# Routing of a mixture of experts: one-hot comparisons made tile by tile, with the token's number multiplied in

## The edit

The wide comparisons go. For each tile VectorE makes the low one-hot with a per-token scalar, and the high one-hot with comparison and product in one instruction; `high` and `low` are f32 instead of f16, and each instruction signals for itself. ScalarE no longer scales. The shared expert's last unit stands ahead of the table on TensorE, and its clip and product stand among the comparisons. GpSimd fetches two blocks before the barrier, and two behind it.

```diff
--- before.py
+++ after.py
@@ -1106,7 +1106,7 @@
     UNITS = T // 512
     CLIPS = {2: 0, 7: 1, 11: 2, 18: 3, 24: 4}
     HIDDEN = {4: 0, 9: 1, 14: 2, 21: 3, 26: 4}
-    BEFORE_RANKS, BEFORE_TABLE = 3, 7
+    BEFORE_RANKS = 3
     with ExitStack() as ctx:
         ph = Phase(nc, ctx, "r0")
         psR = ph.ps("psR", [P, 2, NT, E])
@@ -1133,19 +1133,20 @@
         slot_f = ph.sb("slot_f", [P, 2, NT])
         high_i = ph.sb("high_i", [P, 2, NT], I32)
         low_i = ph.sb("low_i", [P, 2, NT], I32)
-        high = ph.sb("high", [P, 2, NT], F16)
-        low = ph.sb("low", [P, 2, NT], F16)
+        high = ph.sb("high", [P, 2, NT])
+        low = ph.sb("low", [P, 2, NT])
         at_low = g.rows[:].bitcast(F16).rearrange("p t (k c) -> p t k c", k=2)
         at_high = ph.sb("at_high", [P, 2, NT, MOE_BLOCKS], F16)
         token_f = ph.sb("token_f", [P, MOE_BLOCKS])
         late = ph.sb("late", [P, MOE_BLOCKS, E])
         expert_f = ph.sb("expert_f", [P, MOE_BLOCKS])
         expert_c = ph.sb("expert_c", [P, MOE_BLOCKS])
-        (top_ready, ranks_done, halves_ready, low_done, high_done, table_done, table_kept, in_done, gate_in, clipped, silu_done,
+        (top_ready, ranks_done, halves_ready, table_done, table_kept, in_done, gate_in, clipped, silu_done,
          hid_done, y_done, x_done) = (ph.sem(name) for name in (
-            "top_ready ranks_done halves_ready low_done high_done table_done table_kept in_done gate_in clipped silu_done "
+            "top_ready ranks_done halves_ready table_done table_kept in_done gate_in clipped silu_done "
             "hid_done y_done x_done").split())
-        scaled = [ph.sem(f"scaled{k}") for k in range(2)]
+        low_done = [ph.sem(f"low_done{k}") for k in range(2)]
+        high_done = [ph.sem(f"high_done{k}") for k in range(2)]
         route = Routing(ph, g, "rt", g.logits)
         block = ctx.enter_context(nc.Block())
 
@@ -1174,9 +1175,9 @@
                     shared_out(n - 1)
 
             def table(k):
-                pe.wait_ge(low_done, k + 1)
                 for t in range(NT):
-                    pe.wait_ge(scaled[k], t + 1)
+                    pe.wait_ge(low_done[k], t + 1)
+                    pe.wait_ge(high_done[k], t + 1)
                     mm = pe.matmul(psI[:, 0:MOE_BLOCKS], at_low[:, t, k, :], at_high[:, k, t, :],
                                    start=(k == 0 and t == 0), stop=(k == 1 and t == NT - 1))
                 if k == 1:
@@ -1187,11 +1188,10 @@
             pe.wait_ge(top_ready, 1)
             pe.matmul(psR[:, 0, :, :], g.before_mask[:], top_sum[:], start=True, stop=True)
             pe.matmul(psR[:, 1, :, :], g.ones_bf[:], top_sum[:], start=True, stop=True).then_inc(ranks_done, 1)
-            for n in range(BEFORE_RANKS, BEFORE_TABLE):
+            for n in range(BEFORE_RANKS, UNITS):
                 shared(n)
             table(0)
             table(1)
-            shared(UNITS - 1)
             shared_out(UNITS - 1)
 
         @block.scalar
@@ -1206,33 +1206,18 @@
                 act.wait_ge(y_done, n + 1)
                 nc.scalar.copy(g.x[:, 4 * n:4 * n + 4, :], psY[:]).then_inc(x_done, 1)
 
-            def scale(k, first, last):
-                act.wait_ge(high_done, k + 1)
-                for t in range(first, last):
-                    nc.scalar.activation(at_high[:, k, t, :], at_high[:, k, t, :], ACT.Copy, scale=g.token[:, t:t + 1]).then_inc(scaled[k], 1)
-
-            for n in range(5):
+            for n in range(UNITS):
                 silu(n)
                 if n:
                     keep_x(n - 1)
-            scale(0, 0, 6)
-            silu(5)
-            keep_x(4)
-            scale(0, 6, NT)
-            scale(1, 0, 8)
-            silu(6)
-            keep_x(5)
-            scale(1, 8, NT)
             route.exponent(act)
-            silu(7)
-            keep_x(6)
-            keep_x(7)
+            keep_x(UNITS - 1)
             act.wait_ge(x_done, UNITS)
 
         @block.gpsimd
         def _(pool):
             pool.wait_ge(table_kept, 1)
-            for n in range(4):
+            for n in range(2):
                 ring.fetch(n)
 
         @block.vector
@@ -1292,22 +1277,25 @@
             v.tensor_copy(low[:], low_i[:]).then_inc(halves_ready, 1)
             dve.wait_ge(halves_ready, 2)
 
-            def compare_high(k):
-                v.tensor_tensor(at_high[:, k, :, :], g.count16[:, 0:MOE_BLOCKS].unsqueeze(1).to_broadcast([P, NT, MOE_BLOCKS]),
-                                high[:, k, :].unsqueeze(2).to_broadcast([P, NT, MOE_BLOCKS]), ALU.is_equal).then_inc(high_done, 1)
-
-            def compare_low(k):
-                v.tensor_tensor(at_low[:, :, k, :], g.count16[:].unsqueeze(1).to_broadcast([P, NT, P]),
-                                low[:, k, :].unsqueeze(2).to_broadcast([P, NT, P]), ALU.is_equal).then_inc(low_done, 1)
-
-            compare_high(0)
+            def compare(k, first, last):
+                for t in range(first, last):
+                    v.tensor_scalar(at_low[:, t, k, :], g.count16[:], low[:, k, t:t + 1], None, ALU.is_equal).then_inc(low_done[k], 1)
+                    v.tensor_scalar(at_high[:, k, t, :], g.count16[:, 0:MOE_BLOCKS], high[:, k, t:t + 1], g.token[:, t:t + 1],
+                                    ALU.is_equal, ALU.mult).then_inc(high_done[k], 1)
+
+            compare(0, 0, 12)
             clip_gate(5)
-            compare_high(1)
+            compare(0, 12, 24)
             multiply(5)
-            compare_low(0)
+            compare(0, 24, NT)
             clip_gate(6)
-            compare_low(1)
+            compare(1, 0, 8)
             multiply(6)
+            compare(1, 8, 18)
+            clip_gate(7)
+            compare(1, 18, 28)
+            multiply(7)
+            compare(1, 28, NT)
             then(v.tensor_tensor(late[:], g.block_index[:].unsqueeze(2).to_broadcast([P, MOE_BLOCKS, E]),
                                  ends[:].unsqueeze(1).to_broadcast([P, MOE_BLOCKS, E]), ALU.is_ge))
             then(v.tensor_reduce(expert_f[:], late[:], AX.X, ALU.add))
@@ -1317,8 +1305,6 @@
             then(v.tensor_scalar(token_f[:], psI[:, 0:MOE_BLOCKS], float(MIDDLE), None, ALU.add))
             v.tensor_copy(g.source[:], token_f[:]).then_inc(table_kept, 1)
             route.weigh(dve, g.weight)
-            clip_gate(7)
-            multiply(7)
 
 
 class Ring:
@@ -1377,8 +1363,9 @@
         @block.gpsimd
         def _(pool):
 
-            for n in range(4, N):
-                pool.wait_ge(turned, n - 3)
+            for n in range(2, N):
+                if n >= 4:
+                    pool.wait_ge(turned, n - 3)
                 ring.fetch(n)
 
         @block.sync
```

## What the kernel has to compute

```python
logits = xn @ router_w
probs = jax.nn.softmax(logits, axis=-1)
topv, topi = jax.lax.top_k(probs, 2)
topv = topv / jnp.sum(topv, axis=-1, keepdims=True)
comb = jnp.sum(jax.nn.one_hot(topi, 8, dtype=xn.dtype) * topv[..., None], axis=1)
for e in range(8):
    out = out + comb[:, e:e + 1] * _swiglu(xn, gate_up_w[e], down_w[e])
out = out + _swiglu(xn, shared_gate_up_w, shared_down_w)
```

## Where the time went without the edit

| what | value |
|---|---|
| time, median of 3 runs | 1628.51 us (1625.48 to 1628.62) |
| the profiled execution's own time | 1629.56 us |
| its span in the profile | 1627.6 us |
| PE, DVE, ACT, POOL busy, share of the span | 90%, 68%, 63%, 31% |
| mean granted clock of TensorE | 0.958 |
| VectorE's first one-hot comparison starts | 680.51 us |
| last copy of x in the stage starts, length | 709.75 us, 0.58 us |
| first transpose of the experts' stage starts | 711.48 us |

### Its profile

One profiled execution on the slowest core, in us unless ns is written; L12 is line 12 of the kernel. 1 busy time (PEld: TensorE's weight loads), 2 busy tenths in 40 slices (PEclk: granted clock), 3 DMA queues, 4 the chain that ended last, 5 costly groups with the idle time before them and its releaser, 6 DMA issues. The chain is left out here.

```text
span 1627.6 us, 39764 instructions
## 1 busy us (share of the span) xinstructions
PE 1471.4 (90%) x11750; PEld 1118.5 (69%) x11751; DVE 1100.2 (68%) x3551; ACT 1021.3 (63%) x2726; POOL 496.8 (31%) x828
## 2 busy tenths in 40 slices
PE   7999999999999787779999968888888886999998
PEld 5777777777777575558888845555555554777697
DVE  6776777767777478756666526787778773775565
ACT  7877877777777455466666536666666663564454
POOL 4332333323333235023333122222232203452133
PEclk9999999999999987879999969999999997999899
DMA  6000000000000130001111110000000000000000
GB/s 211 2 0 0 0 0 0 0 0 0 0 0 1 40 137 27 7 24 44 43 43 44 34 48 14 14 10 10 13 13 7 13 1 1 1 2 1 1 26 26
DMA packets 34078, 34.77 MB, mean 21 GB/s; under 512 B 5600, under 2 KB 29792, under 8 KB 33248
## 3 DMA queue, kind: packets, MB, share of 16 engines
q1 hardware_dynamic: 29664, 25.07, 4.8%
q0 software_dynamic: 4352, 8.92, 2.1%
HBM read 25.07 MB, written 8.91 MB: 21 GB/s over the span
## 5 line engine op out<-in xcount | busy, mean ns | idle before, releaser
L622 POOL TENSOR_SCALAR a_prob<-a_prob,a_inv 128x128 f32<-128x128 f32 (+1 forms) x256 | 126.3, 503 | 346.9 <-DVE a_inv L511 346.9
L441 ACT ACTIVATE a_prob<-a_psS,a_low 128x128 f32<-128x128 f32 (+1 forms) x512 | 208.9, 427 | 1.1 <-DVE a_low L501 1.1
L1806 ACT ACTIVATE a_probT<-a_psZ 128x512 f32<-128x512 f32 x256 | 139.0, 595 | 89.6 <-PE a_psZ L1592 71.5
L501 DVE CUSTOM_DVE_ANT_0 a_psS<-a_psS,a_bias 128x128 f32<-128x128 f32 (+1 forms) x512 | 167.4, 388 | 37.7 <-PE a_psS L315 18.3
L1889 DVE TENSOR_REDUCE a_low<-a_psS 128x4 f32<-128x1024 f32 x128 | 156.2, 1220 | 52.7 <-remote 34.2
L432 ACT COPY a_probT<-a_psT 128x384 f32<-128x384 f32 x256 | 123.1, 481 | 74.7 <-PE a_psT L361 66.4
L361 PE MATMUL a_psT<-ident,a_prob 128*128 128x128 f32 x768 | 132.7, 282 | 4.9 <-ACT a_probT L432 2.4
L1333 POOL DMA_INDIRECT d_rows<-rows_dram,source x72 | 68.2, 947 | 194.4 <-PE e_psX L1415 143.1
L315 PE MATMUL a_psS<-a_qk 64*128 64x128 f32 (+1 forms) x1024 | 119.6, 352 | 1.3 <-ACT a_qk L424 1.2
L361 PEld LDWEIGHTS a_psT<-ident,a_prob 128*128 128x128 f32 x768 | 84.7, 140 | 46.1 <-issue 34.8
L351 PE MATMUL a_psO<-a_probT,a_v 128*64 128x256 f32 (+1 forms) x1024 | 111.5, 339 | 0.6 <-DVE a_o L525 0.6
(11 more groups left out here) (376 smaller groups left out, 4217.2 us busy)
## 6 DMA issues: line engine op xcount, KB each, us to landing
sorted_out<-e_y SPq DMA_DIRECT2D x72, 64.0 KB, 1.6
in_lo<-in_gate_up SPq DMA_DIRECT2D x4, 1024.0 KB, 6.9
x<-in_x SPq DMA_DIRECT2D x8, 256.0 KB, 6.3
down<-in_down SPq DMA_DIRECT2D x1, 2048.0 KB, 15.1
rows_dram<-rows SPq DMA_DIRECT2D x8, 256.0 KB, 2.2
out<-x SPq DMA_DIRECT2D x8, 256.0 KB, 2.3
d_rows<-rows_dram,source POOLq DMA_INDIRECT x72
a_sel_in<-in_sel SPq DMA_DIRECT2D x1, 1024.0 KB
```

The costliest lines, as they stand in the source:

```text
L441: nc.scalar.activation(prob[:, 2 * (p % 4) + k, lo:hi], psS[:, u, lo:hi], ACT.Exp, bias=low[:, u, i:i + 1], scale=-1.0, accum_out=total[:, ...
L501: nc.vector.tensor_tensor_reduce(psS[:, u, lo:hi], psS[:, u, lo:hi], bias0[:, 2 * p + k, lo:hi], 1.0, LEAST, ALU.add, ALU.min, low[:, u, i ...
L622: nc.gpsimd.tensor_scalar(w, w, inv[:, 2 * (q % 2) + 1, i:i + 1], 1.0, ALU.mult, ALU.mult).then_inc(norm_done[1], 1)
L1806: nc.scalar.activation(probT[:, (p + half + 1) % 2, 2 * half + c, :, :].rearrange("p j s -> p (j s)"), psZ[:, c, :], ACT.Exp, scale=-1.0). ...
```

## Timing with the edit

Slower: a run takes 0.54% more time than it did.

The changed kernel took 1637.01 us, the median of 9 runs (1635.1 to 1640.62), against 1628.52 us for the kernel before (10 runs, 1625.48 to 1630.5): a ratio of 1.0054, 95% interval 1.0044 to 1.0064. It is slower, by about half a per cent. The direction holds in both pairs, the size does not. Which chip the first pair ran on is not on record.

What follows compares the result with a forecast made beforehand. The prediction took VectorE's 128 narrow comparisons to bound the routing stage: 680.5 + 25.6 + 3.6, then 2.5 to source, 2.8 fetches and 1.1 barrier, experts at 716.1, 4.6 us later. Predicted 1633.1 us, range 1627.0 to 1637.5.

Steps and rivals of the forecast that it cites:

- VectorE would become the limit: Routing stage, comparisons: 128 narrow VectorE instructions, 25.6 us for 64 pairs plus 3.6 us, put the last comparison at 709.7.
- the table would be late: Routing stage, after the comparisons: expert numbers 2.0 and source 0.5 us put the table at 712.2, some 10.4 us later.
- The reason given for adding the stage's loss to the whole kernel: From the tokens' slots to the experts' first transposed block: time adds one for one, as TensorE does little but wait.
- The cost of a pair: VectorE, per tile: low comparison 0.19 us plus high comparison 0.21 us, 0.40 us together, 25.6 us for 64.
- The other way that the prediction named: VectorE comparisons: 16-bit streams four times as fast, scalar cost hidden, 0.27 us, kernel 1624.8 us; faster by over 0.2%: 0.15.
- The end of the stage: After source at 712.2: two fetches with gaps 2.8 us, then barrier 1.1 us; experts start at 716.1 instead of 711.48.
- The last shared unit was to give back 8 us: TensorE's last shared unit, moved ahead of the table: lying under the comparisons it gives back 8 us, not enough.
- The total: Whole kernel: experts start 4.6 us later, giving 1633.1 us, range 1627.0 to 1637.5; slower by over 0.2%: 0.60.

## Afterwards

### Why the prediction was right on the stage, and where its terms missed

**The main cause.** The kernel got slower because 128 narrow VectorE comparisons take longer than four wide ones and 64 ScalarE scalings beside them. With the wide comparisons put back into the changed kernel the stage from the first comparison to the experts' start took 28.1 instead of 35.3 us and the kernel 0.9975 of the time before. With the narrow ones put alone into the kernel before, the same stage went from 31.0 to 36.7 us. The prediction said that VectorE would become the limit, that the table would be late, and that the moves of the last shared unit and of two fetches would give back only a part. All three hold. The larger part lies in the high one-hot, where the product was fused in: at the spacings below, 64 high comparisons fill 13.1 us where two wide ones filled 5.1, and 64 low ones 10.6 us where two wide ones filled 8.8.

**The reason given for adding the stage's loss to the whole kernel.** It was that TensorE does little in this stage but wait. That was a misreading, though the addition held:

```profile
680.00:712.00 32.00, 22.14 (x145) 14.86 (x144) 20.98 (x24) 23.13 (x76) 4.06 (x4) 0.84 0.03 9
```

Before, TensorE (the first figure behind the length) was busy for 22.1 of these 32 us. The loss is added because the experts cannot start before the table, the fetches and the barrier, not because TensorE is idle.

**The cost of a pair, one low and one high comparison: forecast 0.40 us, measured 0.37 us.** The low comparison, 128 wide with one per-token scalar, takes 248 ns, and the next instruction starts 0.165 us after it; the high one, only 72 wide but with two such scalars, takes 296 ns and holds VectorE for 0.205 us. The comparisons with the clips and products among them lasted 27.3 us where 29.2 were forecast. The reading behind it was right in the main: what each instruction costs apart from its columns decides. How much of it is the per-token scalar and how much the second operation of the high comparison no run separates. The other way that the prediction named, 0.27 us a pair with the scalar's cost hidden and a kernel of 1624.8 us, did not come: 128 f32 columns with one scalar took 286 ns in the kernel before, the low comparison, 128 f16 columns with one scalar, 248 ns, so half the bytes came with 38 ns less and the rest stayed. On many small instructions in place of one large one the Trainium skill, page "VectorE: DVE Perf Modes", section "The TRN2 errata — SBUF-src ops pay a fixed extra latency per instruction", says that one large tile pays the fixed cost once, and many small tiles pay it each. The trace agrees: 32 x 128 columns in one instruction took 4.41 us, in 32 instructions 32 x 0.165 = 5.3 us.

**The wide comparisons were not what limited the kernel before.** Before, ScalarE's 64 scalings ended at 700.9 us, and VectorE was done with its comparisons at about 696.5 and waited 2.8 us for the table:

```profile
696.52 0.75 DVE L1311 TENSOR_TENSOR r_late<-block_index,r_ends 128x576 f32<-128x576 f32 x1
...
701.29 0.23 DVE L1317 TENSOR_SCALAR r_token_f<-r_psI 128x72 f32<-128x72 f32 x1 [2.77 <-PE r_psI L1180]
```

Taking the scaling from ScalarE gained nothing, because the work went to the engine that had 13.7 us of comparisons and got 23.7 us.

**The end of the stage: forecast 1.1 us from the last fetch to the experts, measured 2.6 us.** That step was wrong. The 1.1 us were read where ScalarE's last copy came last. In the changed kernel GpSimd comes last, and its drain ends 1.67 us after its last fetch, at 715.85 us, with ScalarE done at 713.54. With four fetches ahead of the barrier in the changed kernel the experts start another 2.5 us later. The two misses, 1.9 us too much for VectorE and 1.5 us too little for GpSimd, nearly cancelled, which is luck: forecast 35.6 us from the first comparison to the experts, measured 35.3.

**The last shared unit was to give back 8 us by lying under the comparisons.** Wrong as a statement, though the sum has no such term. Behind the table that unit ran while GpSimd fetched and drained, which it does in any case, and ahead of the table its clip and product (0.6 us each) lengthen VectorE's chain. With narrow comparisons and four fetches ahead of the barrier the stage has 36.7 us with the unit behind the table and 37.8 us with it ahead: the move costs 1.1 us. The two fetches moved behind the barrier gain 2.5 us. Together the moves gave 1.4 us with the narrow comparisons, and 2.9 us with the wide ones.

**The total.** The forecast was 4.6 us; the stage lost 4.3 us in the first pair of profiles and 4.1 in the second, in which both kernels ran on chip 14. There the time followed, 1.0026 (1.0012 to 1.0040), which is 4.3 us (2.0 to 6.5). In the first it was 1.0054, about 8.5 us, so 4 us more than the stage explains, and 1637.01 us lies only 0.5 us inside the stated range. In that pair of profiles 1.0 us lies ahead of the first comparison and 3.3 us behind the experts' start. Of these 3.3 us, 1.9 come in one stretch that holds the same 307 matmuls in both, 764 us behind the experts' start before, where the changed kernel was granted a slightly lower clock (length, busy times, then the granted clock, 0.85 and 0.83; first before, then after):

```profile
1475.20:1532.50 57.30, 52.64 (x307) 38.02 (x305) 28.88 (x82) 22.29 (x43) 7.38 (x13) 0.85 0.00 1
```

```profile
1481.90:1541.10 59.20, 54.23 (x307) 39.88 (x305) 28.90 (x81) 22.26 (x43) 7.39 (x13) 0.83 0.00 1
```

On chip 14 the changed kernel lost the same 1.9 us in this stretch, but was 1.5 us ahead when it came to it. A later start of the experts is not seen to cost more: with a delay of 4.4 us put into the kernel before, the stretch behind the experts' start took 918.0 us, and the time rose by 2.3 us (0.2 to 4.4). On chip 14 that stretch has 916.7 us before and 917.1 after. Why the kernel before was 3 to 4 us shorter there in the first pair alone stays open.

### What to carry to other kernels

Work taken from one engine and fused into an instruction of another is free only if the instruction already exists; here two cheap-looking fusions turned four wide instructions into 128, each with its own start and one or two scalars to fetch, on the engine that then ended last. Before moving work away from the tail of a stage, ask what else fills that tail: a shared unit that hides under four fetches and a drain cost 1.1 us less there than among the work that everything waits for. Count a GpSimd block as ended by its drain, not by its last indirect DMA.

### What the runs showed of the hardware

- Fewer columns do not make a VectorE instruction cheap here: 72 columns with two per-token scalars and two operations took 296 ns, 128 columns with one scalar and one operation 248 ns, both f16, and 72 columns f32 out of PSUM with a constant 231 ns.
- GpSimd's drain behind indirect DMAs ended 1.66 to 1.82 us after the last of them in all eight traces, with two or with four of them ahead of the barrier. Only in the kernels whose last unit is done earlier does this decide when the stage ends.
- The wide f16 comparison takes 4.41 us for 4096 columns, 1.08 ns each, with both inputs broadcast: one is the same row for every tile, the other one value along the whole row. The Trainium skill, page "VectorE: DVE Perf Modes", section "What auto-detection actually checks", gives the mode with two 16-bit values packed into one read to instructions in which every tensor is 16-bit with a step of plus or minus one. The second input here is one value read again and again, a step of zero, and the trace agrees: at 1.08 ns a column no faster mode shows.
- The same code up to the first comparison took 681.6 us in one profile and 679.0 in another on the same chip (14), with TensorE's granted clock at 0.78 and 0.88 of its full level from 655 to 680 us. Differences of 2 us between two spans say little; the length of the stage itself was the same within 0.2 us.
